# Attention and an FP4 feed-forward block on one core: the last batch's units regrouped, rows of maxima sent ahead of operand loads, and the step tables set anew

### What does this kernel compute?

```
k_eff = (W_dq.T @ W_uq.T @ W_uk) per head (16 heads of 8)     v_eff = W_uv.T @ W_o.T per head
c_kv  = x @ W_dkv.T            q = x @ W_dq.T @ W_uq.T
attn  = softmax(causal(q_lat . c_kv / sqrt(8)))               y = attn @ c_kv, through v_eff
x1    = layernorm(x + y)
gate, up = fp4(x1) @ fp4(w_gate).T, fp4(x1) @ fp4(w_up).T     (352 wide)
h     = silu(gate) * up
out   = layernorm(x1 + fp4(h) @ fp4(w_down).T)
```

### Which lines change?

The last batch's order of units, before and after. The first number is the quad, the bracket holds the chunks:

```diff
-    FINAL = [(0, (0, 1)), (1, (0,)), (2, (0,)), (1, (1,)), (3, (0,)), (2, (1,)), (3, (1,))]
+    FINAL = [(0, (0, 1)), (1, (0, 1)), (2, (0,)), (3, (0,)), (2, (1,)), (3, (1,))]
```

SyncE's queue: rows of unit 2 go ahead of the next batch's operand load of quad 0, and the store of chunk 1 of a batch goes from the end of the body in which it is computed to the next body, behind the operand load of quad 3:

```diff
                 if b > 0:
                     operands_in(b, QUADS - 1)
+                if b > 1:
+                    sp.wait_ge(fin_p.sem, fin_p.at(b - 2, 1))
+                    sp.dma_start(out[b - 2, CHUNK:T]..., z[:, 1, :, :]).then_inc(stored[1].sem, 16)
                 if b == B - 1:
...
-                    operands_in(b + 1, 0)
                 max_rows_in(b, 2)
                 if b + 1 < B:
+                    operands_in(b + 1, 0)
                     operands_in(b + 1, 1)
...
                     max_rows_in(b + 1, 0)
-                if b > 0:
-                    sp.wait_ge(fin_p.sem, fin_p.at(b - 1, 1))
-                    sp.dma_start(out[b - 1, CHUNK:T]..., z[:, 1, :, :]).then_inc(stored[1].sem, 16)
```

Of the 336 entries of the tables 193 differ. Those that the prediction speaks of:

```diff
-        "xt": [9, 11], "k": [14, 15], "krest": [18, 20], "q": [21, 21], "v": [19, 25],
+        "xt": [7, 9], "k": [15, 16], "krest": [18, 21], "q": [21, 23], "v": [19, 25],
...
-        "lnstat0": [66, 4], "lnstat1": [65, 5], "lnmean": [66, 6], "lnrstd": [66, 6], "lnnorm": [69, 8], "xamax": [69, 12], "xinv": [69, 13],
-        "xdiv": [69, 13], "xexp": [69, 15], "xmagic": [70, 15], "xround": [70, 17],
+        "lnstat0": [65, 3], "lnstat1": [64, 4], "lnmean": [65, 6], "lnrstd": [66, 6], "lnnorm": [68, 6], "xamax": [68, 9], "xinv": [68, 12],
+        "xdiv": [68, 12], "xexp": [69, 14], "xmagic": [69, 14], "xround": [69, 18],
...
-        "zstat0": [53, 67], "zstat1": [58, 69], "zmean": [60, 69], "zrstd": [60, 69], "znorm": [62, 71],
+        "zstat0": [50, 67], "zstat1": [56, 71], "zmean": [60, 71], "zrstd": [60, 71], "znorm": [61, 71],
...
-        "x1t": [63, 63, 79, 79], "down": [86, 86, 101, 101],
+        "x1t": [60, 63, 79, 81], "down": [85, 87, 98, 103],
...
-        "xinv": [54, 54, 79, 79], "xdiv": [54, 54, 79, 79], "xexp": [54, 54, 79, 79], "xmagic": [54, 54, 79, 79], "xround": [56, 56, 79, 79],
+        "xinv": [54, 54, 81, 81], "xdiv": [56, 57, 81, 81], "xexp": [59, 60, 81, 81], "xmagic": [59, 60, 81, 81], "xround": [59, 63, 81, 81],
...
-        "zstat0": [86, 86, 101, 101], "zmean": [88, 88, 111, 111], "zrstd": [88, 88, 111, 111], "znorm": [90, 91, 111, 111],
+        "zstat0": [86, 87, 101, 104], "zmean": [86, 87, 113, 116], "zrstd": [88, 88, 113, 116], "znorm": [90, 90, 113, 116],
```

More of the change, by code:

```diff
@@ L150, in build @@
-        "hround": [13, 21, 27, 36, 44, 45, 52, 55], "ht": [16, 26, 31, 40, 47, 49, 58, 62],
+        "gate": [4, 8, 17, 24, 30, 35, 41, 48], "up": [6, 14, 22, 27, 32, 36, 42, 50], "clamp": [4, 8, 17, 27, 32, 35, 44, 49],
+        "ln": [6, 14, 22, 28, 32, 37, 45, 50], "sig": [6, 14, 22, 28, 33, 38, 45, 50], "h": [7, 14, 23, 31, 33, 38, 49, 52],
+        "amax": [10, 15, 23, 31, 34, 42, 49, 52], "hwide": [10, 15, 25, 31, 37, 42, 49, 52], "hinv": [10, 17, 25, 32, 39, 42, 49, 53],
+        "hdiv": [10, 17, 25, 32, 39, 42, 49, 53], "hexp": [11, 21, 26, 33, 40, 44, 50, 54], "hmagic": [12, 23, 27, 36, 42, 44, 51, 55],
@@ L170, in build @@
[L170 removed]
+        "gate": [64, 65, 69, 70, 83, 83, 87, 88], "up": [66, 70, 73, 77, 85, 85, 87, 93], "clamp": [64, 66, 70, 72, 83, 83, 87, 92],
+        "ln": [65, 68, 72, 75, 83, 86, 88, 92], "sig": [65, 69, 72, 75, 83, 86, 88, 93], "h": [66, 70, 73, 77, 85, 86, 92, 94],
+        "amax": [66, 70, 74, 77, 85, 86, 93, 94], "hwide": [66, 71, 74, 77, 85, 86, 93, 95], "hinv": [66, 71, 74, 77, 85, 87, 93, 95],
+        "hdiv": [66, 71, 74, 77, 85, 87, 93, 95], "hexp": [67, 73, 75, 77, 85, 87, 93, 97], "hmagic": [67, 74, 75, 77, 86, 88, 93, 97],
```

15 lines of the change are left out of this document (4 added, 11 removed).

### What did one profiled run look like?

How to read it: one execution, slowest core, us unless ns; L and a number is a source line. 1 busy time by engine, 2 the same in 40 slices (tenths; PEclk the granted TensorE clock), 3 DMA queues, 4 the chain that set the end, 5 groups by cost and what they waited for, 6 DMA issues and landing times.

```text
span 675.3 us, 15248 instructions
## 1 busy us (share of the span) xinstructions
PE 538.9 (80%) x5866; PEld 248.4 (37%) x5866; DVE 508.4 (75%) x867; ACT 437.4 (65%) x663; POOL 334.6 (50%) x518
## 2 busy tenths in 40 slices
PE   6285989788798899988897998987988888696443
PEld 3132343333243344434343435344434334232323
DVE  1498786688888778788797778797787875728774
ACT  3311776577687778786687878775678878755320
POOL 5620122110456865655676756656567547618352
PEclk9655999999999999999899999999799999978666
DMA  3498007702120293020320760020300000000000
GB/s 83 105 219 177 1 4 162 168 3 57 50 55 19 51 208 74 1 58 17 85 54 1 168 150 15 19 56 19 74 17 5 1 2 4 0 17 17 0 10 23
DMA packets 33625, 37.98 MB, mean 56 GB/s; under 512 B 5344, under 2 KB 19616, under 8 KB 33552
## 3 DMA queue, kind: packets, MB, share of 16 engines
q1 hardware_dynamic: 33552, 37.00, 23.3%
HBM read 19.64 MB, written 16.78 MB: 54 GB/s over the span
## 4 chain that ended last, share of the span: by engine, by line
PE 42%; DVE 25%; issue 10%; POOL 10%; ACT 8%; DMA 3%; SPq 2%; POOLq 0%; DVEq 0%; ACTq 0%
PE yt_ps L703 13%; DVE top L996 13%; PE ring L665 6%; PE ring L682 6%; PE misc L617 3%; PE misc L635 3%; ACT probs L856 2%; PE ring L649 2%; DMA q_op<-top_t 2%; PE misc L587 2%; PE misc L602 2%; POOL h L1481 1%; PE misc L591 1%; DVE gu L1091 1%; DVE x_amax L1068 1%
## 5 line engine op out<-in xcount | busy, mean ns | idle before, releaser
L996 DVE TENSOR_REDUCE top<-ring 128x2 f32<-128x1024 f32 (+1 forms) x320 | 312.2, 1004 | 74.5 <-PE ring L649 37.7
L856 ACT ACTIVATE probs<-ring 128x1024 f32<-128x1024 f32 x288 | 291.8, 1025 | 66.9 <-PE ring L649 37.7
L703 PE MATMUL yt_ps<-probs,v_op 128*32 128x512 f32 (+3 forms) x1536 | 160.8, 507 | 1.7 <-ACT probs L856 1.6
L665 PE MATMUL ring<-k_op,q_op 56*128 56x512 f16 (+3 forms) x768 | 125.2, 348 | 33.8 <-DMA q_op<-scratch_q 13.5
L682 PE MATMUL ring<-q_op,k_op 59*128 59x512 bf16 (+3 forms) x768 | 120.8, 337 | 29.3 <-DVE top L996 17.5
L665 PEld LDWEIGHTS ring<-k_op,q_op 56*128 56x128 bf16 x768 | 37.9, 95 | 150.2 <-issue 95.0
L682 PEld LDWEIGHTS ring<-q_op,k_op 59*128 59x128 f16 x768 | 37.3, 94 | 95.5 <-issue 47.7
L1470 POOL TENSOR_TENSOR r<-r,yq 128x128 f32<-128x128 f32 x32 | 15.0, 468 | 97.6 <-DVE yq L1038 97.6
L649 PE MATMUL ring<-ident,mask_s 64*128 64x64 bf16 x1024 | 58.2, 196 | 0.0
L649 PEld LDWEIGHTS ring<-ident,mask_s 64*128 64x128 bf16 x1024 | 46.6, 100 | 17.6 <-issue 3.1
L649 PEld LDWEIGHTS ring<-ident,mask_t 64*128 64x128 bf16 x1024 | 45.5, 97 | 15.8 <-issue 2.6
(11 more groups left out here) (197 smaller groups left out, 766.3 us busy)
## 6 DMA issues: line engine op xcount, KB each, us to landing
q_op<-scratch_q SPq DMA_DIRECT2D x30, 224.0 KB
k_op<-scratch_k SPq DMA_DIRECT2D x30, 224.0 KB
scratch_k<-k_part SPq DMA_DIRECT2D x32, 192.0 KB, 3.3
scratch_q<-q_part SPq DMA_DIRECT2D x32, 128.0 KB, 3.0
scratch_q<-q_part SPq DMA_DIRECT2D x16, 192.0 KB, 3.3
xp<-in_L_attn_x_dram SPq DMA_DIRECT2D x4, 512.0 KB, 5.3
r<-in_L_attn_x_dram SPq DMA_DIRECT2D x8, 256.0 KB, 2.9
out_dram<-z SPq DMA_DIRECT2D x6, 256.0 KB, 2.2
```

The costliest lines, as they stand in the source:

```text
L665: last = nc.tensor.matmul(ring[slot][:, e, at:at + n], q_op[lo:lo + ROWS, pair, i * P:(i + 1) * P], k_op[lo:lo + ROWS, pair, kc * CHUNK:kc ...
L703: last = nc.tensor.matmul(yt_ps[32 * q:32 * (q + 1), lo:CHUNK], v_op[:, j, 4 * a + q, :], probs[:, place[tile] % P_RING, q % 2, at:at + CH ...
L856: nc.scalar.activation(probs[:, n % P_RING, :, :], ring[(2 * n + 1) % 3][:, :, :], ACT.Exp, scale=SCALE).then_inc(t_exp.sem, 1)
L996: last = nc.vector.tensor_reduce(top[:, kc, :, p, i], ring[slot][:, :, at:at + w], AX.X, ALU.max)
```

### What were the times without the change?

| what | value |
|---|---|
| median of three executions | 678.11 us |
| profiled execution | 677.1 us, span 675.3 us, granted clock 0.913 of full |
| busy: PE, DVE, ACT, POOL | 80%, 75%, 65%, 50% of the span |
| exponentials of batches 0, 1, 2 (first to next first) | 122.0, 142.7, 142.4 us |
| batch 3, from its first exponential to its last one's start | 140.8 us |
| from there to the end | 62.9 us |
| DMA | 37.98 MB, the queue's packets 23.3% of 16 engines' time |

### What did the forecast say?

It took a mixture to bound the kernel, no engine full: PE's idle times one by one, VectorE setting the pace behind the last scores. Terms summed to 20.2 us, seven tenths (14.1) off 678.1 gave 664.0 us, range 655 to 676.

### Did it help?

The kernel now needs 1.0% less time.

The changed kernel takes 671.6 us (median of 4 runs, 670.4 to 673.2) against 678.2 before: a ratio of 0.990, 95% interval 0.987 to 0.993. So it is some 6 us faster, where 14 were forecast. The profiled execution took 670.4 us with a span of 668.6 (675.3 before).

What follows compares the result with a forecast made beforehand.

Steps and rivals of the forecast that it cites:

- A: Batch 0: rows of maxima ahead of operand loads remove PE's idle before unit 2's first probability tile; gain 3.8 us.
- E: Entry into the last batch, step 69 to step 4: becomes like the boundary before; gain 3.9 us, between 0 and 3.9.
- F: Within the last batch: wait for rows gone, residual load of chunk 1 later; net gain 0.3 us, between -1.5 and 1.9.
- D: Chunk 0's norm chain one step earlier (68, 69): shortens PE's idle at step 70 in three batches; gain 3.4 us.
- rival 4: Chunk 0's norm chain a step too early: ScalarE waits longer, half clock at all three boundaries; 684 us, chance 0.11.
- B: q split over steps 21 and 23: removes PE's 1.56 us wait in batches 1 and 2; gain 3.1 us.
- C: Chunk 1's norm chain earlier: halves ACT's wait before step 14's exponential and PE's loss behind it; gain 1.9 us.
- G: Steps 54 to 66 of the last batch: PE waits at x1t 0 instead of h 7, first gate sooner; gain 1.3 us.
- H: Behind the last scores: DVE's 3.02 us wait for down's second half freed, other moves netted; gain 2.5 us.
- The rule weighed at H: Two-SBUF-input DVE and GpSimd instructions exclude each other; all eight h divides beside POOL's rounding cost 3.3 us, chance a quarter.
- The factor of seven tenths: Share of the summed 20.2 us gain let through, for VectorE's next maxima and new waits from moved entries: 14.1 us.
- Rival 2: VectorE absorbs PE's removed waits; only A, H and half of E remain, 8.3 us: 669.8 us, chance 0.21.

Runs made afterwards that it cites:

- e1: Kernel before with only the change's SyncE order and order of units in the last batch, all tables as before: 0.987, 669.5 us.
- e3: Changed kernel with chunk 0's norm chain and chunk 1's z statistics back at their old steps: 0.995, 674.6 us.
- e18: The changed kernel itself timed a second time, beside e17 on one chip: 0.991, 672.3 us.
- e9: e1 plus only the changed kernel's norm chain of chunk 0 and z statistics of chunk 1: 0.986, 668.5 us.
- e8: Changed kernel with only chunk 0's statistics and mean a step later, as before; normalisation and quantisation stay early: 0.999, 676.9 us.
- e14: Changed kernel with the transposes of x, k and the q split back at their old steps: 0.990, 671.2 us.
- e5: e1 plus q split over steps 21 and 23, k one step later, transposes of x two steps earlier: 0.991, 672.4 us.
- e13: e9 plus only chunk 1's norm chain at its new steps: 1.002, 679.5 us.
- e6: e5 plus the new norm chain tables; the changed kernel with hidden-chunk and end tables as before: 1.004, 680.8 us.
- e16: e9 plus the four new tables of the last batch's end alone: 0.984, 667.6 us.
- e17: The kernel of e16 again, timed beside the changed kernel on one chip: 0.987, 668.4 us.
- e2: Changed kernel with the four tables of the last batch's end as before: 0.994, 673.3 us.

### Why was the prediction wrong, step by step?

The forecast was 14.1 us, 20.2 in terms. Each term with what it measured, from the segments and from the ratios of kernels that differ by it alone (ratio difference times 677 us):

- **A, E, F** (SyncE order, last batch): forecast 8.0, e1 9.0 (its interval reaches from 6 to 12). Right. A 3.8, measured 3.2 at its place with no idle left; the 1.6 us that steps 18 to 23 add are the clock's luck. E 3.9, measured 4.6 in its segment, some clock included, as forecast. The small F can't be told apart.
- **D** (chunk 0's norm chain): forecast 3.4, measured 3.2 (e3 against the changed kernel; 2.2 against e18) and 0.7 (e9 against e1). The segments give 1.5 and 1.8 us at the two later boundaries (e9 against e1). Size right within this, path half wrong: the wait for the mask that I meant to shorten is 0.46 us longer. What went is idle time of PE: 2.23 us at step 70 became 1.29, near the 1.1 us forecast, and its wait for the rounding of x at the transpose, 1.16 us in e1 ahead of batch 2, is gone. The half clock had little part in it (e8, the rows of e1). The sign to look for, ScalarE's wait under 1.3 us, failed; the warning of rival 4 was real (e8) and not met.
- **B** (q split): forecast 3.1 "between 0 and 3.1". The 1.56 us are gone and the gain is zero with its companions (e14), minus 3 without them (e5, overlapping intervals). PE's wait at the second product is now:

```profile
369.34 1.12 PE L587 MATMUL misc<-x_t,aq 128*128 128x512 f32 x2 [0.44 <-DVE gu L1091]
```

   The lower bound was wrong: it had no room for what the later q does to POOL, whose parts of q, 1.78 us, now start at step 23.
- **C** (chunk 1's norm chain): forecast 1.9, between 0 and 3.8. ScalarE's wait at step 14 is 0.92 us, under 1 as the check asked. Alone the edit costs 11 us (e13). "The POOL divide will be done in time" looked at the chain's own operations; what counts is who stands behind them. The prediction also never mentions that the end of this chain, the rounding of x, goes a step later: from a stretch in which POOL has time into the one in which it is fullest (rows of e9 and e6).
- **G and H** (the end): forecast 3.8. Alone they bring between -1 and +1 (e16, e17 against e9), with the new FFN 2 (e2). G came as described: PE waits 3.69 us at x1t 0, and steps 54 to 65 take 1.5 less, though 0.5 of this is there in e1 with the old tables (29.4 us before, 28.9, 27.9 changed). But steps 66 to 71 take 2.1 more, which no term had. Of H's items the 3.02 us wait is 1.34 now; in e1, with the old tables, it is 1.71 already, so the tables brought 0.4 of it. The wait for eg two rows ahead of it is 2.52 us (3.15 before):

```profile
579.23 0.66 PE L611 MATMUL misc<-ident,xq 128*128 128x128 f32 x2 [3.69 <-DVE xq L1165]
```
```profile
630.39 0.34 DVE L1170 TENSOR_SCALAR eg<-eg 128x352 f32<-128x352 f32 x1 [2.52 <-ACT eg L841]
...
633.25 0.42 DVE L1191 TENSOR_TENSOR z<-misc,x 128x256 f32<-128x256 f32 x1 [1.34 <-PE misc L635]
```

- **The rule weighed at H.** It supposed that DVE divides of h (L1182) meet POOL more often. They met it less: eight still take 524 to 1191 ns, but their mean fell from 758 to 608, so one long one instead of three. In its place other passes of DVE got longer: x<-r,mv from 423 to 791 ns on average, x<-x,rstd from 590 to 864, the k remainder (L982) from 744 to 952. Together with others DVE's busy time rose by 6.3 us; with the tables as before (e1) it is 507.1. In the trace all passes of these lines that took over 800 ns ran beside a POOL instruction. That agrees with the rule (the Trainium skill, SBUF — State Buffer, "SBUF: two separate sides": two SBUF inputs on DVE and a GpSimd instruction exclude each other), but it hit instructions other than the ones I had counted. Lines with one input grew too, which the rule as I had weighed it leaves out: the exponent mask (L1083) from 424 to 528 ns on average, the clamp (L1170) from 371 to 525.

Changed kernel, the line of the divides, with the mean last:

```profile
L1182 DVE TENSOR_TENSOR hx<-h,h_inv 128x352 f32<-128x352 f32 x8 | 4.9, 608 | 0.3
```

The step that failed is the sentence that priced the moves meeting a visible wait and took "the others as noise". They are not noise: unpriced entries lengthened steps 24 to 29 by 2.1 us in two batches, 6 to 11 by 0.8 in two and, against e1, by 0.4 in the last, and 66 to 71 of the last batch by 2.1. Of the 8.8 us forecast for B, C, G and H nothing is left: all tables together, D's gain among them, cost 2 to 3 us (e1 against the changed kernel, overlapping intervals). The factor of seven tenths was meant for this but was laid over all terms alike. The terms outside the tables needed none (9.0 of 8.0); of those inside, D apart, nothing arrived.

Rival 2 came nearest in time (669.8), but not by its mechanism. Batches 1 and 2 stayed near 141 us with their listed waits gone, as it said; but at the new wait VectorE was not busy, it stood waiting for POOL. The waits of DVE's maximum of h for POOL's h (us in total, times, longest), in the kernel before, the changed kernel, e17 and e6:

```profile
DVE h_amax L1100 <- POOL h L1481: 3.6, 4, 2.7
```
```profile
DVE h_amax L1100 <- POOL h L1481: 11.3, 5, 3.8
```
```profile
DVE h_amax L1100 <- POOL h L1481: 3.3, 3, 2.7
```
```profile
DVE h_amax L1100 <- POOL h L1481: 14.1, 4, 5.5
```

The prediction never looked at POOL by stretch. Its 50% of the earlier trace rows is an average over stages; in e9, whose middle steps are those of the kernel before, steps 18 to 23 of batch 1 read (POOL is the last before the clock):

```profile
216.80:232.20 15.40, 12.20 (x118) 5.17 (x110) 11.89 (x15) 11.33 (x19) 13.37 (x16) 1.00 0.31 67
```

13.37 of 15.4 us are POOL's: in these six steps it is the fullest engine, and this is where the change put the rounding of x and the later q ahead of h 2.

### What carries over to other kernels?

Where queues are walked in order, price an operation's move by what stands behind it on every engine of its chain in the stretch, not by the wait that it removes; the engine with the lowest share over the span can be the full one in those six steps. Follow a chain to its last operation: one that goes later while the rest goes earlier can be what costs. Edits outside the jointly set tables (a transfer order, the order of units) added up here as priced; edits inside them did not, and one of them, priced at a gain of 2, made a loss of 11 alone. Ask of each part of a change whether it is worth its keep alone: here the transfer order and the order of units gave the whole gain. And when a clock and a gap change together, look for a run in which only one of them did.
